# Prefetch hints for the closing branches of the visit loops of a graph network kernel

## The edit

```diff
-                with act.Fori(1, n_bodies - 1) as i:
+                with nc.Fori(1, n_bodies - 1, engines=[ENG.Activation], hint_back_edge=True) as i:
                     visits(Q, base + i * Q, codes(act, ENG.Activation, i, 1, Q))
...
-                with pe.Fori(1, n_bodies - 1) as i:
+                with nc.Fori(1, n_bodies - 1, engines=[ENG.PE], hint_back_edge=True) as i:
                     visits(Q, base + i * Q, codes(pe, ENG.PE, i, -LAG_SUM, Q))
...
-            with pe.Fori(0, n_bodies) as i:
+            with nc.Fori(0, n_bodies, engines=[ENG.PE], hint_back_edge=True) as i:
                 code = codes(pe, ENG.PE, i, 0, Q)
                 for k in range(Q):
...
-                with dve.Fori(1, n_bodies - 1) as i:
+                with nc.Fori(1, n_bodies - 1, engines=[ENG.DVE], hint_back_edge=True) as i:
                     visits(Q, base + i * Q, codes(dve, ENG.DVE, i, -LAG_ADD, Q + LAG_ADD + 1), l)
...
-            with dve.Fori(1, n_bodies) as i:
+            with nc.Fori(1, n_bodies, engines=[ENG.DVE], hint_back_edge=True) as i:
                 code = codes(dve, ENG.DVE, i, -LAG, Q + LAG)
                 for k in range(Q):
```

## What the kernel has to compute

```python
# attention layer, three times (4 heads of 32)
e = leaky_relu(alpha_s[src] + alpha_d[dst], 0.2)
ex = exp(e - segment_max(e, dst)[dst])
alpha = ex / (segment_sum(ex, dst)[dst] + 1e-16)
h = segment_sum((h @ Ws)[src] * alpha, dst) + b        # relu between layers
...
# relational layer, once (8 relations)
msg = (x @ W)[rel, src] + bias_term[rel]
gate = sigmoid(sum(msg * gate_weight[rel]) + gate_bias[rel])
x = relu(segment_sum(msg * gate, dst) + x @ loop_weight)
```

## Where the time went without the edit

| | |
|---|---|
| time, median of 3 (lowest to highest) | 4348.55 us (4346.89 to 4348.62) |
| profiled execution | 4348.78 us, span 4346.9 us |
| mean granted clock of TensorE | 0.826 |
| PE, weight loads (PEld) busy | 2681.3 us (62%), 2330.3 us (54%) |
| VectorE (DVE) busy | 2482.7 us (57%) |
| ScalarE (ACT) busy | 1889.5 us (43%) |
| GpSimd (POOL) busy | 3049.3 us (70%) |
| chain that ended last | POOL 64%, issue 23%, DMA 5%, DVE 3% |

### One profiled run, no edit

The page is one execution under the profiler, slowest core; times in us unless marked ns, Lnnn a source line. Parts: engine busy times, 40 slices in busy tenths (PEclk is TensorE's granted clock), DMA queues, the critical chain, the costliest instruction groups (busy, mean ns, idle before and its releaser), DMA issues.

```text
span 4346.9 us, 83085 instructions
## 1 busy us (share of the span) xinstructions
PE 2681.3 (62%) x17143; PEld 2330.3 (54%) x17144; DVE 2482.7 (57%) x7327; ACT 1889.5 (43%) x3830; POOL 3049.3 (70%) x3164
## 2 busy tenths in 40 slices
PE   3666666666566666666666666666646555555555
PEld 2565565555455655555555555555533444444544
DVE  5666666666666666666666666666675222222324
ACT  1665565565465655565545566556534000000000
POOL 3777777776577777777567777777723777777774
PEclk7999899998799999899879999999977555565556
DMA  2222222222122222222122222222203122222111
GB/s 76 55 54 55 54 54 54 54 54 48 46 54 55 54 54 54 53 54 53 38 56 55 54 54 55 54 53 54 54 14 145 53 53 53 53 53 53 53 52 45
DMA packets 121639, 237.50 MB, mean 55 GB/s; under 512 B 51618, under 2 KB 66575, under 8 KB 121560
## 3 DMA queue, kind: packets, MB, share of 16 engines
q0 software_dynamic: 100352, 211.74, 20.9%
q1 hardware_dynamic: 18104, 22.62, 1.5%
q10 hardware_dynamic: 3104, 2.43, 0.2%
HBM read 216.77 MB, written 19.81 MB: 54 GB/s over the span
## 4 chain that ended last, share of the span: by engine, by line
POOL 64%; issue 23%; DMA 5%; DVE 3%; SPq 1%; PE 1%; DVEq 1%; ACT 1%; POOLq 0%; ACTq 0%
POOL ring L345 64%; DMA ring<-xtab,idx_gat 3%; DMA ring<-gtab,idx_rel 1%; DVE h_fm L937 1%; SPq L283 1%; ACT ring L461 1%; PE bank L552 0%; DMA ring<-in_edge_type_dram 0%; POOLq L216 0%; DVEq L894 0%; PE bank L526 0%; SPq L269 0%; DMA xtab<-stage 0%; DVE ring L879 0%; PE bank L599 0%
## 5 line engine op out<-in xcount | busy, mean ns | idle before, releaser
L345 POOL DMA_INDIRECT ring<-xtab,idx_gat x2352 | 2256.5, 959 | 774.4 <-issue 689.8
L514 PE MATMUL bank<-ident,lmask 128*128 128x128 f32 x3552 | 632.8, 305 | 952.8 <-DVE lmask L806 878.9
L526 PE MATMUL bank<-ring,pe_w 128*128 x7104 | 1068.5, 298 | 72.2 <-ACT pe_w L403 68.6
L391 ACT ACTIVATE relu<-bank,ad 128x512 f32<-128x512 f32 x888 | 611.2, 688 | 1009.5 <-PE bank L514 996.4
L526 PEld LDWEIGHTS bank<-ring,pe_w 128*128 128x128 f32 x7104 | 957.1, 209 | 143.0 <-issue 140.4
L514 PEld LDWEIGHTS bank<-ident,lmask 128*128 128x128 f32 x3552 | 421.2, 152 | 1135.4 <-DVE lmask L806 1050.9
L345 POOL DMA_INDIRECT ring<-gtab,idx_rel x784 | 742.3, 947 | 329.2 <-issue 220.5
L526 PE MATMUL bank<-ring,lmask 128*128 x2368 | 532.1, 407 | 467.6 <-DVE lmask L1019 467.6
L526 PEld LDWEIGHTS bank<-ring,lmask 128*128 128x128 f32 x2368 | 478.8, 306 | 521.6 <-issue 521.4
L806 DVE TENSOR_TENSOR lmask<-ring,dist 128x512 f32<-128x512 f32 x888 | 615.2, 693 | 202.6 <-issue 202.6
L846 DVE CUSTOM_DVE_ANT_0 nz<-bank,relu,nmax_old 128x512 f32<-128x512 f32 x888 | 661.2, 745 | 5.1 <-ACT relu L391 4.9
(11 more groups left out here) (125 smaller groups left out, 863.8 us busy)
## 6 DMA issues: line engine op xcount, KB each, us to landing
ring<-xtab,idx_gat POOLq DMA_INDIRECT x2352
gtab<-ring SPq DMA_DIRECT2D x25, 512.0 KB, 2.6
ring<-gtab,idx_rel POOLq DMA_INDIRECT x784
xtab<-stage SPq DMA_DIRECT2D x15, 332.5 KB, 3.5
out_dram<-x_nm SPq DMA_DIRECT2D x4, 384.0 KB
wr_sb<-in_L_gnn_W_dram ACTq DMA_DIRECT2D x1, 512.0 KB, 13.9
relb_bc<-in_L_gnn_bias_term_dram ACTq DMA_DIRECT2D x1, 512.0 KB, 14.8
gw_bc<-n_L_gnn_gate_weight_dram ACTq DMA_DIRECT2D x1, 512.0 KB, 12.2
```

Of the source, the lines that this page charges most:

```text
L345: pool.indirect_dma_start(ring[:, g % RING, j, 0:width], None, table, bass.IndirectOffsetOnAxis(idx[:, g * J + j:g * J + j + 1], 0)).then_ ...
L391: act.activation(relu4[:, b, :], ps_scores[b][:], ACT.Relu, bias=ad4[:, bass.ds(window_of(act, code), 1)], scale=4.0).then_inc(s_relu, 1)
L514: last = pe.transpose(ps_scores[b][:, j * P:(j + 1) * P], lmask[:, b, j, :], ident[:])
L526: last = pe.matmul(ps_sum[b][:, 0:width], lhsT=weights[:, b, j, :], rhs=ring_flat[:, bass.ds(slot * (J * RW) + j * RW, width)], start=(j = ...
```

## On the chip

Change in run time: +0.19%.

| | before | after |
|---|---|---|
| time, median of 20 runs | 4349.32 us (4342.68 to 4355.85) | 4357.55 us (4353.52 to 4364.4) |
| ratio (95% interval) | | 1.0019 (1.0012 to 1.0025) |
| span of the profiled execution | 4346.9 us | 4355.2 us |
| instructions in it | 83085 | 83473 |

The change costs about 8 us (0.0012 to 0.0025 of 4349 us: 5.2 to 10.9 us). The 388 additional instructions are one hint per body: 141 on VectorE, 142 on PE, 105 on ScalarE.

A forecast was written before the change was run, and what follows sets the result against it. GpSimd's gathers, one every 1.25 us, were taken to set the pace, with VectorE's savings lost in slack. Terms summed to 0, give or take 3 us, plus a few of drift: 4348.5 us, 8 in 10 between 4343 and 4355.

The forecast's parts named there:

- That the hints save nothing: All loops: any saving at turns becomes VectorE waiting time; sum 0, give or take 3 us, plus a few us of drift.
- the gap at a turn, 1.17 us: VectorE's longest unexplained gap, taken for the loop's turn; saving all of it over 141 turns would give 165 us on VectorE.
- 5.8 us in each body of eight visits: Attention loop: VectorE's 767 us of visits in GpSimd's 980 us per layer leave 5.8 us of slack per body.
- the sum for the work behind the last gathers: Exposed work behind a layer's last gather: only the last stage's loop exit could move, 1 to 3 us once.
- 1 to 3 us there once: Last stage: a changed loop exit, coming with VectorE's last additions, could move the time by 1 to 3 us.
- the 1.85 us that the prediction took for this exit: Last stage: 1.85 us pass before the first of VectorE's last additions, where the loop's exit was placed.
- a few microseconds of drift in GpSimd's cadence: GpSimd's gathers, one every 1.25 us: a few microseconds of drift, added to 0 give or take 3 us.
- VectorE's slack as a wall between the two engines: Changed loops: GpSimd's 784 gathers take 980 us per layer whatever the consumers do; hint instructions vanish in VectorE's slack.
- the ring: Slots for gathered rows between GpSimd and its consumers: practically never full, waits for SyncE's release at most 0.3 us.
- The rival of the prediction: Needed code displaced: turns cost 8.5 us, ring fills, 105 turns x 1.5 us, about 4506 us; slower by over 0.2%: 0.06.

## Afterwards

### Why the prediction was wrong

The main cause that the runs show is VectorE's code arriving late behind its two hinted loops. VectorE stops for 2.9 to 3.2 us behind each attention loop and for 2.0 us in the last normalization, and 4.3 of the 8 us are placed there. The stops come with VectorE's hints alone, and the kernel then took 1.0012 (1.0003 to 1.0021) times as long as before; with the hints of PE and ScalarE alone there are no such stops, and it took 1.0004 (0.9995 to 1.0013) times as long, which includes no change.

- **That the hints save nothing was right, for a reason not given.** The prediction took the gap at a turn, 1.17 us, as something a hint might shorten, and called a saving worthless because VectorE has slack, 5.8 us in each body of eight visits. (That sum leaves out the turn itself, at which two minimum operations start 4.40 us apart and not 2.60; some 4 us are left, still far more than the hints added.) In fact there was nothing to save. In 890 us of an attention layer, with over 30 turns on each engine, the instruction queues moved eight packets, with and without hints: the loops run without reloading code. The turns became longer instead, 1.17 to 1.20 us and, in the relational loop, 3.44 to 3.70 us.
- **The step that failed first is the sum for the work behind the last gathers.** The prediction let the loops' exits count only in the last stage, "1 to 3 us there once", and reasoned that in the attention layers eight visits stand behind the loop. Those eight visits are just where the loss falls. Without a hint one packet of code is loaded while the loop begins, and VectorE's code crosses into it with a gap of 0.65 us; with VectorE's hint that load is missing, and comes in the first visit behind the loop, with a stop of 2.9 to 3.2 us in all three layers. In the last normalization, some 30 us behind the last loop, a gap of 0.24 us becomes 2.0; the 1.85 us that the prediction took for this exit are a wait for PE's sums, 1.60 us after the change. Behind the attention loops VectorE waits for rows now and then, so only a part of the stops shows: in the mean of three traces with VectorE's hints against three without, the stretches from a stage's last gather to the next one's first grew by 1.0, 0.6 and 1.4 us, and the one to the end by 1.3, together 4.3 us. One exposed stop was forecast at 1 to 3 us; there are four.
- **The second step that failed is "a few microseconds of drift in GpSimd's cadence", taken as chance, with VectorE's slack as a wall between the two engines.** Slack does protect the ring: GpSimd's waits for free slots are at most 0.3 us after the change too. It does not protect the gathers. A subtraction of 0.69 us added to VectorE's attention bodies with no hint, inside the slack, made the kernel take 1.0023 times as long (10 us), with the stretches behind the gathers as before; the added operation itself held gathers up. A hint is no such operation, so this shows that slack is no wall, and not how a hint gets through it. With one more straight body behind VectorE's loops, which takes the stops behind the attention loops off the path, the hint on the attention loop still cost 0.0018 (8 us, give or take some 5) against the same kernel without it; its one trace does not show where.
- **What stays open.** About 4 us of the 8 (1 to 7 by the interval) are not placed; when the change was timed a second time it cost 6 us (4362.41 against 4356.40), which leaves about 2. Longer gathers are a candidate: traces with VectorE's hints have 39.6, 52.5 and 45.1 us of them, those without 39.7, 40.3 and 38.5. But the groups overlap (with the straight body behind and no hint it was 49.0), the first two are executions of one and the same kernel, and the first of them, the change as measured, shows no increase. How 0.03 us more at a turn would do it was not shown.
- **The pair of traces misled.** The spans before and after differ by 8.3 us, like the measured 8.2, but some 5 of them are GpSimd's undisturbed period, 1.2484 and 1.2500 us, which takes one or the other value in executions with and without hints alike. The rival of the prediction, turns so long that the ring fills (4506 us), did not occur: turns grew by 0.03 and 0.26 us. What the hint put off was the code behind the loop, once per exit, and not code within it.

### What to carry to other kernels

Look whether a loop reloads code at its turns, by the packets of the instruction queues in a window of many turns, before announcing its branch. Here none went with the turns, and the hint had nothing to save: it only moved the load of the code behind the loop to the moment it was needed. Where a loop's exit leads to work that nothing overlaps, that delay is paid at every exit. And an engine with slack is not free when another engine sets the pace: ask which of its instructions keep the other from starting.

### What the runs showed of the hardware that was not expected

GpSimd's gathers are lengthened by VectorE's operations with two inputs in SBUF. In the kernel before 208 of the 211 gathers that took over 0.98 us, with 39.0 of their 39.7 us beyond the usual, had such an operation in flight 0.1 us after their start; after the change it was 192 of 193. A mask subtraction of 0.69 us that starts 0.5 us before the gather makes it 1.03 us, 0.3 us before 1.20, 0.1 us before 1.41; one that starts 0.1 us or more after it leaves it at 0.94. An example from the timeline of the kernel before:

```profile
1068.62 0.69 DVE L806 TENSOR_TENSOR lmask<-ring,dist 128x512 f32<-128x512 f32 x1 [0.25 <-issue]
...
1068.87 1.25 POOL L345 DMA_INDIRECT ring<-xtab,idx_gat  x1 [0.30 <-issue]
```

The gather seems to wait for the subtraction's end: 1068.62 + 0.69 = 1069.31, 0.44 us after its start, and it took 0.31 us more than usual. VectorE's minimum operation, which reads one input from PSUM and one from SBUF and follows the subtraction, does not do this: of the 644 gathers that had it in flight 0.1 us after their start, one took over 0.98 us (0.99).

It also works the other way round, in a narrow window. In the kernel before 17 mask subtractions took 0.70 to 0.76 us; all of them began within 0.05 us of a gather's start, and those gathers took 0.94 us. One of them:

```profile
368.48 0.76 DVE L806 TENSOR_TENSOR lmask<-ring,dist 128x512 f32<-128x512 f32 x1 [0.23 <-issue]
...
368.52 0.94 POOL L345 DMA_INDIRECT ring<-xtab,idx_gat  x1 [0.30 <-issue]
```

Nearly all of the lengthening falls on the first three visits behind a turn (35.2 of 37.2 us in the attention layers before), since later visits wait for landed rows and so keep a fixed distance to the gathers. The Trainium skill's page "SBUF — State Buffer" ("SBUF: two separate sides") says that GpSimd, when it reads SBUF, and a VectorE operation with two SBUF inputs share a pair of ports that the one that starts first holds for a whole instruction. The trace agrees for the subtraction, which holds a gather up to its own end (0.94 us become up to 1.41 behind a subtraction that began 0.1 us earlier). It does not for the gather: a subtraction that begins 0.1 us or more into a gather of 0.94 us takes its usual 0.69.
